# First attention layer's scores in fp32 by row groups, without bf16 stacks

## What was changed

Queries and keys of the first layer stay in fp32 and in their natural order (two heads of 16 channels in each group of 32 partitions). ScalarE writes the keys a second time as pairs: one copy with the odd heads' channels zero, one with the even heads' zero. GpSimd does the same for the queries. One matmul then takes 32 rows and 512 columns and yields the scores of both heads of a group; four such, one per row group, write four banks. The maxima stay where TensorE turned them, 128 rows, and are added by bf16 matmuls with a selector of ones and zeros. A round covers 8 heads and one half of the rows, in both score buffers; it replaces two groups. The order of the work changes beside that: where round 3, the heads and the value product stand, when the weights of the gated layer are rounded and turned (`turn_weights` in step 1 instead of 0), and these weights get buffers of their own.

```diff
-        parts = [sb(f"parts{i}", [P, PARTS, 4, S], BF16) for i in range(2)]
-        qs0 = sb("qs0", [AUG, NH, S], BF16)
-        ks0 = sb("ks0", [AUG, NH, S], BF16)
+        parts = sb("parts", [P, PARTS, 4, S], BF16)
+        qpair = sb("qpair", [P, KC, 2, S])
+        kpair = sb("kpair", [P, KC, 2, S])
...
# SyncE: stack_part and send_max of the first layer are gone
-                if here[1]:
-                    send_max(i + 1, 0)
...
-                if here[2]:
-                    for pi in range(PARTS):
-                        stack_part(i + 2, 0, pi)
...
# GpSimd
+            def query_pairs(b):
...
+                pool.wait_ge(qk_f32[0], b * N_QK + KC)
+                if later(b):
+                    pool.wait_ge(st_ps, b * GROUPS)
+                for a in range(2):
+                    g.tensor_tensor(qpair[:, :, a, :], qkf[0][:, 0:KC, :],
+                                    half_of_row[:, a:a + 1].unsqueeze(2).to_broadcast([P, KC, S]),
+                                    ALU.mult).then_inc(qpair_done, 1)
...
# VectorE
+                    if first(i + 1):
+                        scale_key_bias()
                         empty_rows()
                         round_weights(0)
...
-                        scale_key_bias()
+                        rows_of_heads()
...
                 if here[0]:
-                    normalise(i, 0)
-                if here[1]:
-                    split_high(i + 1, 0)
-                    split_middle(i + 1, 0)
-                    split_low(i + 1, 0)
-                    if first(i + 1):
+                    if first(i):
                         round_weights(1)
                         round_weights(2)
                         weights()
+                    normalise(i, 0)
...
# ScalarE, biased
+                if L == 0 and qk == 1:
+                    for c in range(KC):
+                        for k in range(2):
+                            a.activation(kpair[:, c, k, :], src[:, c * S:(c + 1) * S], ACT.Identity,
+                                         bias=kbias[:, c, k:k + 1], scale=kscale[:, k:k + 1]).then_inc(qk_f32[0], 1)
...
-                    high_parts(i, 0)
...
# TensorE
+            def quad_rows(g):
+                return slice(2 * HD * g, 2 * HD * (g + 1))
+
+            def row_scores(i, k, r):
+
+
+                b, t, c = i + k, r // 2, r % 2
+                if r == 0:
+                    pe.wait_ge(qk_f32[0], b * N_QK + 6)
+                for g in range(QUAD):
+                    if g % 2 == 0:
+                        dst = scores[g // 2].fill(pe, i, smax[0], GROUPS, 2 * r + g // 2 + 1, -k)
+                    last = mm(dst[:, g % 2, :], qkf[0][quad_rows(g), c, t * P:(t + 1) * P],
+                              kpair[quad_rows(g), c, :, :].rearrange("p a s -> p (a s)"), start=True, stop=True)
+                    if g % 2 == 1:
+                        last.then_inc(s_ps, 1)
...
+            def column_scores(i, k, r):
+
+
+                b, c, kt = i + k, r // 2, r % 2
...
+                dst = []
+                for g in range(QUAD):
+                    if g % 2 == 0:
+                        dst.append(scores[g // 2].fill(pe, i, exp_done, GROUPS, 2 * r + g // 2 + 1, -k))
+                    mm(dst[g // 2][:, g % 2, :], qkf[0][quad_rows(g), KC + c, kt * P:(kt + 1) * P],
+                       qpair[quad_rows(g), c, :, :].rearrange("p a s -> p (a s)"), start=True, stop=False)
+                for a in range(2):
+                    for g in range(QUAD):
+                        last = mm(dst[g // 2][:, g % 2, a * S:(a + 1) * S], one_head[quad_rows(g), 2 * c + a, :],
+                                  mt[0][quad_rows(g), :], start=False, stop=(a == 1))
+                        if a == 1 and g % 2 == 1:
+                            last.then_inc(st_ps, 1)
...
# TensorE, the order in a step
-                    column_scores(i, -1, (2, 3))
+                    column_scores(i, -1, 1)
+                if here[0]:
+                    turn_tokens(i, 0, 0)
+                if here[-1]:
                     attend(i, -1, 0)
...
+                    column_scores(i, -1, 2)
                     attend(i, -1, 1)
...
                     queries_keys(i, 0, 0, 0)
+                if here[-1]:
+                    column_scores(i, -1, 3)
+                if here[0]:
+                    queries_keys(i, 0, 0, 1)
                 if here[-2]:
                     features(i, -2, 0, 0)
                     features(i, -2, 0, 1)
                 if here[-1]:
+                    attend(i, -1, 2)
                     attend(i, -1, 3)
```

More of the change, by code:

```diff
@@ L50 @@
 ROUND = 1.5 * 2.0 ** 23
-N_STACK, N_COLS, N_MROW = (16 * 12, 16 * 6), 16 * 5, (16, 16 * 2)
+N_STACK, N_COLS, N_MROW = 16 * 6, 16 * 5, 16 * 2
+QUAD = 4
+N_QK = 8
 STRIP = 32
@@ L197, in per_image_layers @@
         mres = [sb(f"mres{i}", [P, T, NH]) for i in range(2)]
-        mpart = [sb(f"mpart{i}", [P, T, P // NH, NH], BF16) for i in range(2)]
-        mt = [sb(f"mt{i}", [PARTS * NH, S], BF16) for i in range(2)]
-        pt = sb("pt", [P, 4, 2, T, S])
+        mpart = [sb(f"mpart{i}", [P, T, P], BF16) for i in range(2)]
+        mt = [sb("mt0", [P, S], BF16), sb("mt1", [PARTS * NH, S], BF16)]
+        pt = sb("pt", [P, QUAD, 4, S])
         kp = sb("kp", [P, T, NH * NF])
@@ L210, in per_image_layers @@
         at = sb("at", [P, KC, S])
-        ptf = pt[:].rearrange("p g h t s -> p (g h t s)")
         kpf = kp[:].rearrange("p t n -> p (t n)")
         qpb = qp[:].rearrange("p q s -> p (q s)").bitcast(BF16)
-        wn = [ptf[:, i * MC * D:(i + 1) * MC * D].rearrange("p (m d) -> p m d", d=D) for i in range(2)]
+        wn = [sb(f"ffn_wn{i}", [P, MC, D])[:] for i in range(2)]
         wdn = kpf[:, 0:KC * HID].rearrange("p (c n) -> p c n", c=KC)
         wq = [qpb[:, i * MC * D:(i + 1) * MC * D].rearrange("p (m d) -> p m d", d=D) for i in range(2)]
-        wdq = outt[:].bitcast(BF16)[:, 0:KC * HID].rearrange("p (c n) -> p c n", c=KC)
+        wdq = parts[:].rearrange("p k c s -> p (k c s)")[:, 0:KC * HID].rearrange("p (c n) -> p c n", c=KC)
         diag = kpf[:, KC * HID:KC * HID + KC * P].rearrange("p (c n) -> p c n", c=KC)
@@ L284, in per_image_layers @@
         qk_f32 = sems("qk_f32", 2)
-        high = sems("high", 2)
-        rest = sems("rest", 2)
+        high = sem("high")
+        rest = sem("rest")
+        row_sums = sem("row_sums")
+        qpair_done = sem("qpair_done")
         v_done = sems("v_done", 2)
-        stack_in = sems("stack_in", 2)
+        stack_in = sem("stack_in")
         s_ps = sem("s_ps")
@@ L360, in read_columns, with stack_part, send_max @@
                     sp.dma_start(columns[row:row + 3], shifted).then_inc(columns_in, 16)
[L362 to L372, removed]
+            def stack_part(b, pi):
                 if pi == 0:
-                    sp.wait_ge(high[L], b + 1)
+                    sp.wait_ge(high, b + 1)
                 else:
-                    sp.wait_ge(rest[L], b * 3 + (1 + pi))
+                    sp.wait_ge(rest, b * 3 + (1 + pi))
                 for row in ROWS_OF_PART[pi]:
[L381 to L395, removed]
+                    dst = qks1[row:STACK:PRODUCTS].rearrange("d n a c s -> d n (a c s)")
+                    sp.dma_start(dst, parts[:, pi].rearrange("p c s -> p (c s)")).then_inc(stack_in, 16)
+            def send_max(b):
+                sp.wait_ge(mt_done[1], b + 1)
+                for c in range(2):
+                    sp.dma_start(qks1[STACK:AUG, :, 0, c, :], mt[1][c:PARTS * NH:2]).then_inc(mrow_in, 16)
             def load_qkv(i, w, bq):
@@ L434, in stack_projection @@
                 sp.wait_ge(pm_split, 5)
-                for r, pi in enumerate((0, 0, 0, 1, 1, 2)):
+                for r, pi in enumerate(PARTS_OF_ROW):
                     load(pms[r:STACK:PRODUCTS], pmp[:, pi, :], pms_in)
@@ L439, in step @@
                 here = present(i)
-                if here[1]:
-                    send_max(i + 1, 0)
                 if here[0]:
+                    if first(i):
+                        stack_projection()
                     for pi in range(PARTS):
-                        stack_part(i, 1, pi)
+                        stack_part(i, pi)
                 if here[3]:
                     write_padded(i + 3)
+                    read_columns(i + 3)
                     if first(i + 3):
-                        read_columns(i + 3)
                         load_qkv(0, w0, b0)
-                        load_x(i + 4)
+                if here[4] and not first(i + 4):
+                    load_x(i + 4)
+                    if here[3] and first(i + 3):
                         rest_of_weights()
-                    else:
-                        read_columns(i + 3)
-                if here[2]:
-                    for pi in range(PARTS):
-                        stack_part(i + 2, 0, pi)
[L457 to L460, removed]
                 if here[0]:
-                    send_max(i, 1)
+                    send_max(i)
```

(117 more changed lines are left out.)

70 lines of the change are left out of this document (32 added, 38 removed).

## The computation

```python
h = edges(gray(x))                                # conv 3x3
h = h + softmax_attention(layernorm(h))           # 16 heads of 16 channels
h = h + layernorm(h) @ ternary(weight).T
h = h + random_feature_attention(layernorm(h))    # 16 heads, 64 features
h = h + quantised_gated_ffn(layernorm(h))         # 704 hidden channels
# softmax attention, the part that changes:
q, k, v = split(x @ w_qkv + b_qkv)
attn = softmax(0.25 * einsum('binc,bjnc->bnij', q, k))
out = einsum('bnij,bjnc->binc', attn, v)
```

## Baseline

| | before |
|---|---|
| median of 3 runs | 551.89 us (549.03 to 553.95) |
| profiled execution | 547.12 us, span 545.3 us |
| mean granted TensorE clock | 0.889 of full |
| TensorE matmul busy | 410.2 us (75%) |
| TensorE weight load busy | 288.2 us (53%) |
| VectorE busy | 393.1 us (72%) |
| ScalarE busy | 242.6 us (44%) |
| GpSimd busy | 79.2 us (15%) |
| moved by DMA | 48.23 MB |

### Its profile

One profiled execution on the slowest core, in us unless ns is written; L12 is line 12 of the kernel. 1 busy time (PEld: TensorE's weight loads), 2 busy tenths in 40 slices (PEclk: granted clock), 3 DMA queues, 4 the chain that ended last, 5 costly groups with the idle time before them and its releaser, 6 DMA issues. The chain is left out here.

```text
span 545.3 us, 9837 instructions
## 1 busy us (share of the span) xinstructions
PE 410.2 (75%) x3740; PEld 288.2 (53%) x3740; DVE 393.1 (72%) x724; ACT 242.6 (44%) x326; POOL 79.2 (15%) x127
## 2 busy tenths in 40 slices
PE   0356596789799699979979979996985845559655
PEld 0144254657577567757757756775754633323243
DVE  1289715857896988889699788868875274279995
ACT  1123072174357338435734733652463403139562
POOL 6000101010101102010111110201010010003326
PEclk9977589899899999989999998997998985669968
DMA  3986107046325605632560570413040040000004
GB/s 110 296 235 125 59 28 196 32 119 162 98 55 144 177 1 118 164 91 65 132 176 0 136 177 2 108 35 96 3 117 3 1 115 3 0 2 0 0 20 135
DMA packets 45089, 48.23 MB, mean 88 GB/s; under 512 B 5634, under 2 KB 38148, under 8 KB 45060
## 3 DMA queue, kind: packets, MB, share of 16 engines
q1 hardware_dynamic: 45060, 47.83, 34.1%
HBM read 18.03 MB, written 4.21 MB: 41 GB/s over the span
## 5 line engine op out<-in xcount | busy, mean ns | idle before, releaser
L687 DVE TENSOR_REDUCE negm<-score 128x4 f32<-128x1024 f32 x64 | 75.8, 1219 | 14.2 <-PE score L1083 13.8
L899 ACT ACTIVATE pt<-score 128x1024 f32<-128x1024 f32 x64 | 62.0, 1026 | 13.6 <-PE score L1113 12.9
L1083 PE MATMUL score<-ks,qs 96*128 96x256 bf16 x256 | 42.6, 310 | 30.4 <-DMA ks<-parts 23.5
L1048 PE MATMUL bank<-xt,wqkv 128*128 128x256 f32 x256 | 62.6, 394 | 1.6 <-ACT xt L870 1.6
L1048 PEld LDWEIGHTS bank<-xt,wqkv 128*128 128x128 f32 x256 | 47.8, 194 | 14.7 <-issue 7.7
L1083 PEld LDWEIGHTS score<-ks,qs 96*128 96x128 bf16 x256 | 24.4, 108 | 46.4 <-DMA ks<-parts 26.7
L517 POOL TENSOR_TENSOR hb<-h,bproj 128x512 f32<-128x512 f32 x16 | 20.3, 1270 | 190.5 <-DVE h L731 131.1
L1113 PE MATMUL score<-qs,ks 99*128 99x256 bf16 x256 | 36.7, 282 | 6.5 <-DMA qs<-mt 5.1
L882 ACT ACTIVATE qkf<-bank,bqk 128x256 f32<-128x256 f32 x64 | 26.7, 467 | 29.5 <-PE bank L1048 29.5
L1026 PE MATMUL heads_out<-columns,wconv 102*32 102x256 f32 x256 | 18.8, 443 | 26.8 <-DMA columns<-padded_gray 26.8
L904 ACT ACTIVATE kp<-kp,small 128x1024 f32<-128x1024 f32 x16 | 18.4, 1149 | 44.3 <-DVE kp L702 44.3
(11 more groups left out here) (162 smaller groups left out, 796.7 us busy)
## 6 DMA issues: line engine op xcount, KB each, us to landing
qks<-parts SPq DMA_DIRECT2D x48, 256.0 KB, 4.3
xin<-in_x SPq DMA_DIRECT2D x8, 768.0 KB, 5.1
columns<-padded_gray SPq DMA_DIRECT2D x24, 256.0 KB
qs<-parts SPq DMA_DIRECT2D x48, 128.0 KB, 2.4
ks<-parts SPq DMA_DIRECT2D x48, 128.0 KB, 2.5
padded_gray<-gpad SPq DMA_DIRECT2D x8, 258.0 KB, 2.5
out_h<-hall SPq DMA_DIRECT2D x8, 256.0 KB, 2.1
wqkv<-in_L_attn_w_qkv SPq DMA_DIRECT2D x1, 768.0 KB, 6.5
```

What stands on the lines that cost most here:

```text
L687: v.tensor_reduce(negm[0][:, t, n:n + 4], score[g % 2][:, :, :].rearrange("p a (b s) -> p (a b) s", b=2), AX.X, ALU.max, negate=True).then ...
L899: a.activation(pt[:, g % 4].rearrange("p h t s -> p h (t s)"), score[g % 2][:, :, :], ACT.Exp).then_inc(exp_done, 1)
L1048: last = mm(dst[:, c * S:(c + 1) * S], wqkv[L][:, kc, col:col + P], xt[:, kc, :], start=(kc == 0), stop=(kc == KC - 1))
L1083: last = mm(dst[:, j // 2, (j % 2) * S:(j % 2 + 1) * S], qs0[0:STACK, n, t * P:(t + 1) * P], ks0[0:STACK, n, :], start=True, stop=True)
```

## Measured

New time over old: 1.0618, so slower.

The changed kernel takes 584.19 us (583.75 to 587.0, 4 runs) beside 550.46 us for the kernel before (547.23 to 553.95, 4 runs): ratio 1.0618, 95% interval 1.0552 to 1.0685. That is 34 us slower, outside the predicted range.

The account below looks back on a forecast made before the run. TensorE was taken to set the pace, busy 43.5 of 48 us. A net 1.6 us an image, 13 us over eight images, and 8 us at the start gave 551.9 - 13 - 8 = 531 us, range 510 to 549.

Parts of the forecast that it names:

- the row scores and the wait ahead of them: First layer's row scores on TensorE: four row rounds 4.3 us an image, 3.3 us less waiting, 0.5 us for tied buffers.
- the tie of both score buffers to one round: Both score buffers serve one round, so exponentials and scores alternate more strictly: put at 0.5 us an image.
- The columns: First layer's column scores on TensorE with the bf16 matmuls adding the maxima: 6.3 us an image, about 2 for the maxima.
- The price of the fp32 rows: Row scores on TensorE: four row groups overlap, so eight rounds, rows and columns, take 8.6 us an image, rows 4.3.
- The waits that would vanish: TensorE's waits for the stacked keys and copied maxima: both transfers vanish, saving 3.5 us an image.
- VectorE's relief: VectorE loses three bf16 splits of the first layer: 1.23 + 0.69 + 1.23 = 3.1 us an image.
- The start: Before the steady images: no 9.4 us VectorE wait for the qkv bias, weights rounded later, first keys unstacked; gain 8 us.
- row groups that don't overlap: Score matmuls on TensorE run singly, 28 us an image, kernel some 690 us; chance of slower by over 1% 0.11.
- overlap by pairs alone: Score matmuls on TensorE overlap only two at a time: kernel about 590 us; no chance of its own given.

## Looking back

### Why the prediction was wrong

The forecast was 531 us, 21 us faster than 551.9. The kernel became 34 us slower, 584.2 beside 550.5 us.

**Main cause.** In the image pipeline TensorE sets the pace, and the change gives it more to do. In fp32 the scores of an image cost it 7.3 us (rows), 4.7 us (columns) and 1.7 us (the matmuls that add the maxima), 13.7 us in all; the stacked bf16 form cost 4.9 + 4.3 = 9.2 us. With nothing changed but the operands of the score matmuls, from fp32 to bf16, the changed kernel takes 543.4 us instead of 584.2: the time of the fp32 matmuls is worth 41 us, more than the whole loss. A round of four matmuls falls from 1.14 to 0.39 us with it.

**The step that failed: the row scores and the wait ahead of them.** The forecast was 4.3 us an image for the four row rounds, 3.3 us less waiting ahead of them, and 0.5 us for the tie of both score buffers to one round: TensorE's row scores with the idle time ahead of them should have fallen from 8.7 to about 5.3 us an image. They rose to 9.4. The columns came out as forecast, 4.7 + 1.7 us beside 6.3. Two terms were wrong.

*The price of the fp32 rows.* The row groups do run side by side, as assumed: four fp32 matmuls of 512 columns take 1.14 us. But the rows cost 7.3 us of busy time, not 4.3. A round needs two score buffers, and in two of an image's four row rounds the second comes free after the first pair has begun. Two matmuls side by side then take 1.13 us, as long as four, so a split round costs 2.1 to 2.3 us at full clock, and the four rounds 6.7; the other 0.6 us came where the granted clock was lower. The Trainium skill ("TensorE: Matmul & The Clock Gate", "Why this matters for your kernels") says of small matmuls that one of 32 rows takes as long as one of 128, and that the gain is tile concurrency alone. The trace agrees on the concurrency, 1.13 us for two row groups and 1.14 for four; no run here has a single matmul of 32 rows, so the first half isn't shown. Waiting until both buffers are free does not help: TensorE's busy time for the row scores fell by 1.9 us an image, its wait grew by 2.7, and the kernel took 597.2 us. So the early pair runs in a gap that exists anyway, and the tie, put at 0.5 us, hides in both terms. A kernel in which an fp32 round needs one buffer alone was not run, so what the tie costs by itself stays open.

*The waits that would vanish.* The forecast took 3.5 us an image for the wait on the stacked keys (3.3 of it) and the copied maxima, because the trace names the DMA as the last releaser. Behind it another wait ended 0.4 us later: VectorE's key subtraction of the second layer, which frees the second score buffer. In the kernel before with the keys' and queries' transfers left out for all images but the first, TensorE's idle time ahead of the row scores was 18.7 us from 150 to 390 us instead of 19.8, now under VectorE's name, and the kernel took 546.0 us beside 549.2. So these transfers were worth 3 us in all, where 3.3 us in each of seven images would have made 23.

**VectorE's relief: rightly left out of the sum.** 3.1 us an image of splits went. Leaving them out too, in that same kernel, took it from 546.0 to 544.8 us, a difference within the noise. They stood ahead of the chain that holds TensorE (projection, residual, values, statistics, key maximum, key subtraction), not in it. In the changed kernel VectorE spends the time waiting: for the row scores 20.2 us in five images where it was 8.9.

**The start: wrong.** The forecast was a gain of 8 us; the first image's projection came 6.3 us later. VectorE's wait of 9.4 us for the qkv bias did go, but it was not in TensorE's way: TensorE's wait for the second convolution's columns was 8.6 us before and 9.2 after. Then the first image's scores take longer. TensorE's granted clock is low there, about as before (mean from 60 to 100 us 0.77, before 0.76), the first image's four row rounds take 11.3 us, where the stacked form took 6.9 there, and no other image's work hides them. Last, TensorE waits 3.4 us for the image's heads, which VectorE normalises behind the weights' rounding. With the rounding and turning put back where they stood that wait was 1.3 us and the projection 5.5 us late instead of 6.3, and the kernel took 582.8 us, not told apart from 584.2.

**What was said of a slower end.** The strongest way to end slower was said to be row groups that don't overlap, at some 690 us, and overlap by pairs alone was put at about 590. The measured time is near 590 by chance: all four row groups overlap, only two of an image's eight rounds run as pairs, and that adds about 2 us an image, some 17 us. The rest comes from the wait that stayed and from the start.

**What could be gained at all.** The kernel before, freed of the stacks' transfers and the splits and burdened with nothing new, takes 544.8 us, 1% less. The change paid about 4.5 us of TensorE an image for that; its wait ahead of the scores fell by some 1.9 us, since half filled pairs now run in a part of it. The steady images account for 3.4 us each. How the remaining loss between the start and the third image and that at the end (7.3 us, in which the last image still has its share) divides between rounds at the low clock and longer chains was not measured by itself.

### What to carry to other kernels

Price a packed matmul by the row groups that its waits let it fill at once, not by those that it has: if a packed group needs two buffers that come free one after the other, it either waits for the last or runs half full at the full price, here 2.1 to 2.3 us instead of 1.14. Before counting a wait as won, look for the next event that the same instruction needs, here the VectorE operation that ended 0.4 us behind the DMA; the cheapest test is the old kernel with the suspected cost left out and nothing put in, and it said 1% before any rewriting. With TensorE over 90% busy, about two thirds of the work taken from it came back as time: 1.1 of 1.7 us an image without the maxima's matmuls, 41 us in all of the 7.6 us an image that bf16 operands save. Work taken from the other engines is worth only what stands in TensorE's chains.

### What the runs showed of the hardware

- Four fp32 matmuls of 32 rows, 128 by 512 columns, in four row groups and four banks take 1.14 us (mean granted clock of the stretch 0.96 to 1.00); two of them take 1.13. With bf16 operands both take 0.39 us.
- Eight bf16 matmuls of 32 rows and 256 columns by four row groups take 0.40 us (0.39 in the kernel with bf16 operands), beside 1.04 us for eight of 96 rows and 256 columns one after the other.
- Thus a round of four fp32 matmuls, two heads in each row group (1.14 us for 8 heads of half an image), costs a little more than eight stacked bf16 matmuls for the same scores (1.04 us): what four groups at once gave was spent on fp32.
- After 1.84 us of idle time the granted clock of TensorE was 0.70 (mean) over the next pair in one image, and 1.00 in another.
